# Cross-attention scores by quarters of the array, with the heads regrouped over three PSUM banks

**Trace summary.** One profiled execution on the slowest core, in us unless ns is written; L12 is line 12 of the kernel. 1 busy time (PEld: TensorE's weight loads), 2 busy tenths in 40 slices (PEclk: granted clock), 3 DMA queues, 4 the chain that ended last, 5 costly groups with the idle time before them and its releaser, 6 DMA issues. The chain is left out here.

```text
span 3243.3 us, 53378 instructions
## 1 busy us (share of the span) xinstructions
PE 2813.8 (87%) x18513; PEld 1724.1 (53%) x18545; DVE 1858.8 (57%) x4564; ACT 1582.8 (49%) x4328; POOL 678.3 (21%) x758
## 2 busy tenths in 40 slices
PE   8678988679999997779888999999998889969993
PEld 4635652435555554346556553455533355659992
DVE  5655765548788775858566642266423547843334
ACT  6325953237777774841346532155421539813330
POOL 3110030112212210112035620065300003311113
PEclk9878999789999999889999999999999989969996
DMA  1010020200000001000010010000000000241112
GB/s 72 2 19 1 2 86 0 72 1 2 2 2 2 1 13 52 1 14 2 17 41 1 1 64 0 7 1 1 4 26 14 7 23 2 80 174 36 36 33 83
DMA packets 36129, 80.63 MB, mean 25 GB/s; under 512 B 9089, under 2 KB 24530, under 8 KB 32050
## 3 DMA queue, kind: packets, MB, share of 16 engines
q1 hardware_dynamic: 30962, 64.68, 5.6%
q0 software_dynamic: 4368, 11.93, 1.3%
q10 hardware_dynamic: 560, 0.93, 0.1%
HBM read 63.18 MB, written 14.02 MB: 24 GB/s over the span
## 5 line engine op out<-in xcount | busy, mean ns | idle before, releaser
L2553 ACT ACTIVATE scores<-scores,min 128x128 f32<-128x128 f32 (+7 forms) x256 | 198.5, 775 | 87.0 <-DVE min L2536 82.8
L2534 DVE TENSOR_SCALAR zero_marks<-psum 128x128 f32<-128x128 f32 (+7 forms) x256 | 192.2, 751 | 67.3 <-PE psum L2466 65.5
L2536 DVE CUSTOM_DVE_ANT_0 scores<-psum,zero_marks 128x128 f32<-128x128 f32 (+7 forms) x256 | 194.1, 758 | 30.4 <-issue 1.6
L2473 PE MATMUL psum<-ident,scores 128*128 128x128 f32 x1152 | 172.9, 277 | 16.7 <-ACT probsT L2570 13.8
L2570 ACT ACTIVATE probsT<-psum 128x128 f32<-128x128 f32 (+7 forms) x256 | 163.0, 637 | 31.7 <-PE psum L2473 31.1
L3996 PE MATMUL psum<-Hn,W 128*128 128x512 f32 x384 | 169.7, 605 | 8.0 <-PEq L54 8.0
L1701 ACT ACTIVATE XT<-psum,early_weights 128x128 f32<-128x128 f32 x312 | 89.0, 368 | 175.3 <-PE psum L1621 175.3
L2473 PEld LDWEIGHTS psum<-ident,scores 128*128 128x128 f32 x1152 | 123.3, 141 | 55.9 <-issue 30.6
L1621 PE MATMUL psum<-early_weights,XT 128*128 128x128 f32 x1248 | 149.3, 278 | 1.5 <-DVE XT L1666 1.5
L1621 PEld LDWEIGHTS psum<-early_weights,XT 128*128 128x128 f32 x1248 | 144.5, 193 | 8.2 <-issue 5.4
L3844 POOL TENSOR_TENSOR probs<-probs,stat 128x512 f32<-128x512 f32 (+1 forms) x128 | 123.2, 986 | 101.0 <-DVE stat L3808 98.6
(11 more groups left out here) (635 smaller groups left out, 6704.1 us busy)
## 6 DMA issues: line engine op xcount, KB each, us to landing
W<-in_L3f_W SPq DMA_DIRECT2D x16, 1024.0 KB, 12.8
L3f_y_rows<-early_weights SPq DMA_DIRECT2D x39, 128.0 KB
early_weights<-in_L2f_Wqkv SPq DMA_DIRECT2D x2, 1536.0 KB
W<-in_L2f_W SPq DMA_DIRECT2D x2, 1536.0 KB
XT<-in_xT SPq DMA_DIRECT2D x1, 2048.0 KB, 7.6
Xtok<-in_xtok SPq DMA_DIRECT2D x1, 2048.0 KB
L0f_rows<-Xtok SPq DMA_DIRECT2D x4, 512.0 KB, 2.9
W<-in_L0f_W SPq DMA_DIRECT2D x2, 1024.0 KB
```

The costliest lines, as they stand in the source:

```text
L2473: ins = pe.transpose(turned[:, kt * P:(kt + 1) * P], Sc[:, i % ROT, kt * P:(kt + 1) * P], K.ident[:])
L2534: dve.tensor_scalar(zero[:, i % 2, 0:n], sc(i)[:, 0:n], 0.0, -NEG, ALU.is_equal, ALU.mult)
L2536: dve.tensor_tensor_reduce(Sc[:, i % ROT, 0:n], sc(i)[:, 0:n], zero[:, i % 2, 0:n], 1.0, -NEG, ALU.add, ALU.min, low[:, i % ROT:i % ROT + ...
L2553: act.activation(p, p, ACT.Exp, bias=low[:, i % ROT:i % ROT + 1], scale=-1.0, accum_out=sums[:, u % 2, h:h + 1]).then_inc(s["exp_done"], 1)
```

**Old kernel.**

| | before |
|---|---|
| median of 3 runs | 3248.57 us (3239.93 to 3249.87) |
| profiled execution, its own time | 3245.3 us |
| its span | 3243.3 us |
| granted TensorE clock, mean | 0.928 |
| busy: PE / DVE / ACT / POOL | 2813.8 / 1858.8 / 1582.8 / 678.3 us |
| layer 0 stage, 296.5 to 434.0 us: PE / DVE / ACT busy | 134.37 / 99.31 / 122.34 of 137.50 us, clock 0.98 |
| ALiBi stage, 2674.0 to 2812.5 us: PE / DVE / ACT busy | 133.81 / 111.33 / 131.57 of 138.50 us, clock 0.99 |

**Computes.**

```python
q = heads(x @ Wq + bq)                       # B, 16 heads, 1024, 16
k, v = heads(ctx @ Wk + bk), heads(ctx @ Wv + bv)   # B, 16 heads, 154, 16
scores = q @ k.T / sqrt(16)                  # layer 3: - slope[head] * |distance|
out = softmax(scores) @ v                    # B, 16 heads, 1024, 16
y = out.reshape(B, 1024, 256) @ Wo + bo
x = layernorm(x + y)
```

**Patch.** The scores of a step are made in five products instead of three. Three products with 32 rows each (a quarter of the array's rows: heads 0 and 1, 2 and 3, 4 and 5) write 308 columns to banks 0, 1 and 2; then two products with all 128 rows write head 6 behind the pair in bank 0 and head 7 behind the pair in bank 1, 154 columns each. The groups of heads by bank change with it, so the minima go in the order of banks 2, 0, 1, ScalarE takes the heads in the order 0, 1, 6, 2, 3, 7, 4, 5, and the twelve blocks of transposed probabilities are dealt to the banks in another order. The scores of a step now wait for both of VectorE's copies out of the banks before any product; before, only the last product waited for the second copy.

```diff
-GROUPS = ((0, 1, 2), (4, 5, 6), (3, 7))
+GROUPS = ((0, 1, 6), (2, 3, 7), (4, 5))
+TURN_BLOCKS = (0, 1, 2, 9, 3, 4, 5, 10, 6, 7, 8, 11)
...
                         q = QT[:, c, token(n):token(n) + P]
-                        keys = Kb[:, c, b, :].rearrange("p (h k) -> p h k", h=HPC)
                         if n >= 2:
-                            pe.wait_ge(s["probs_out"], 2 * (n - 2) + 1)
+                            pe.wait_ge(s["probs_out"], 2 * (n - 1))
                             pe.wait_ge(s["probs_out_act"], n - 1)
-                        for g, half in ((0, slice(0, 64)), (1, slice(64, P))):
-                            pe.matmul(sc(n, g)[:, 0:3 * CTX], q[half, :], keys[half, 4 * g:4 * g + 3, :], start=True, stop=True).then_inc(s["scored"], 1)
-                        if n >= 2:
-                            pe.wait_ge(s["probs_out"], 2 * (n - 2) + 2)
-                        pe.matmul(sc(n, 2)[:, 0:2 * CTX], q, keys[:, 3::4, :], start=True, stop=True).then_inc(s["scored"], 1)
+                        for g in range(3):
+                            own = slice(2 * HD * g, 2 * HD * (g + 1))
+                            ins = pe.matmul(sc(n, g)[:, 0:PK], q[own, :], Kb[own, c, b, g * PK:(g + 1) * PK], start=True, stop=True)
+                        ins.then_inc(s["scored"], 1)
+                        for g in range(2):
+                            pe.matmul(sc(n, g)[:, PK:PK + CTX], q, Kb[:, c, b, (6 + g) * CTX:(7 + g) * CTX], start=True, stop=True).then_inc(s["scored"], 1)
...
-                            pair, i = divmod(j, PKT)
+                            pair, i = divmod(TURN_BLOCKS[j], PKT)
...
-                        dve.wait_ge(s["scored"], 3 * n + g + 1)
+                        dve.wait_ge(s["scored"], 3 * n + (2, 3, 1)[g])
...
-                        if n + 1 < steps:
-                            for g in (0, 2, 1):
+                        if n + 1 < steps:
+                            for g in (2, 0, 1):
                                 minima(n + 1, g)
...
-                        for h in range(HPC):
-                            if h in (0, 3, 4):
-                                act.wait_ge(s["min_done"], 3 * n + {0: 1, 3: 2, 4: 3}[h])
+                        for m in range(HPC):
+                            g, i = divmod(m, 3)
+                            h = GROUPS[g][i]
+                            if i == 0:
+                                act.wait_ge(s["min_done"], 3 * n + (2, 3, 1)[g])
...
-                            if h in (3, 6, 7):
+                            if m in (2, 5, 7):
                                 last.then_inc(s["exp_done"], 1)
-                            if h == 2 and n >= 1:
+                            if m == 2 and n >= 1:
                                 probs_out(n - 1)
-                            if h == 3 and n >= 2:
+                            if m == 3 and n >= 2:
                                 recip_out(n - 2)
```

More of the change, by code:

```diff
@@ L815, in values @@
                                 own = slice(2 * HD * g, 2 * HD * (g + 1))
-                                last = pe.matmul(K.bank[6 + n % 2][own, 0:P], Vb[0:r, c, b, i, g, :], PT[0:r, n % 2, PKT * g + i, :],
+                                last = pe.matmul(K.bank[6 + n % 2][own, 0:P], Vb[0:r, c, b, i, g, :], PT[0:r, n % 2, TURN_BLOCKS.index(PKT * g + i), :],
                                                  start=(i == 0), stop=(i == PKT - 1), skip_group_check=True)
@@ L835, in minima @@
                         heads = GROUPS[g]
-                        dve.wait_ge(s["scored"], 3 * n + g + 1)
+                        dve.wait_ge(s["scored"], 3 * n + (2, 3, 1)[g])
                         if alibi:
-                            if g == 0 and n >= 2:
+                            if g == 2 and n >= 2:
                                 dve.wait_ge(s["turned"], 3 * (n - 1))
-                            if g == 0:
+                            if g == 2:
                                 dve.wait_ge(s["biased"], n // B + 1)
@@ L843, in minima @@
                                 ins = dve.tensor_tensor_reduce(probs(n)[:, h * CTX:(h + 1) * CTX], sc(n, g)[:, i * CTX:(i + 1) * CTX],
-                                                               bias_of[:, (n // B) % 2, h, :], 1.0, -NEG, ALU.add, ALU.min, st(n, 0)[:, h:h + 1])
+                                                               bias_of[:, (n // B) % 2, h, :], 1.0, -NEG, ALU.add, ALU.min, st(n, 0)[:, 3 * g + i:3 * g + i + 1])
                         else:
-                            if g == 0 and n >= 2:
+                            if g == 2 and n >= 2:
                                 dve.wait_ge(s["exp_done"], 3 * (n - 1))
-                            own = st(n, 0)[:, 4 * g:4 * g + 3] if g < 2 else st(n, 0)[:, 3::4]
-                            ins = dve.tensor_reduce(own, sc(n, g)[:, 0:len(heads) * CTX].rearrange("p (h k) -> p h k", h=len(heads)), AX, ALU.min)
+                            ins = dve.tensor_reduce(st(n, 0)[:, 3 * g:3 * g + len(heads)], sc(n, g)[:, 0:len(heads) * CTX].rearrange("p (h k) -> p h k", h=len(heads)), AX, ALU.min)
                         ins.then_inc(s["min_done"], 1)
@@ L898, in _ @@
                             act.wait_ge(s["recip_done"], n - 1)
-                        for h in range(HPC):
-                            if h in (0, 3, 4):
-                                act.wait_ge(s["min_done"], 3 * n + {0: 1, 3: 2, 4: 3}[h])
+                        for m in range(HPC):
[3 more added lines that the diff above has]
+                                act.wait_ge(s["min_done"], 3 * n + (2, 3, 1)[g])
                             p = probs(n)[:, h * CTX:(h + 1) * CTX]
-                            g, i = next((g, heads.index(h)) for g, heads in enumerate(GROUPS) if h in heads)
                             src = p if alibi else sc(n, g)[:, i * CTX:(i + 1) * CTX]
-                            last = act.activation(p, src, ACT.Exp, bias=st(n, 0)[:, h:h + 1], scale=-1.0, accum_out=st(n, 1)[:, h:h + 1])
-                            if h in (3, 6, 7):
+                            last = act.activation(p, src, ACT.Exp, bias=st(n, 0)[:, m:m + 1], scale=-1.0, accum_out=st(n, 1)[:, h:h + 1])
+                            if m in (2, 5, 7):
                                 last.then_inc(s["exp_done"], 1)
-                            if h == 2 and n >= 1:
+                            if m == 2 and n >= 1:
                                 probs_out(n - 1)
-                            if h == 3 and n >= 2:
+                            if m == 3 and n >= 2:
                                 recip_out(n - 2)
```

**Predicted.** TensorE was taken to bound the layer 0 stage and VectorE's copy loop the ALiBi stage. Gains of about 7 and 3 to 4 us sum to about 11 us, giving 3236 us, range 3226 to 3246 us.

**Effect.** New time over old: 0.9982, so close to no change.

The changed kernel takes 3241.03 us (median of 20 runs, 3237.15 to 3252.65) against 3247.81 us (20 runs of the kernel before, 3239.93 to 3251.57). The ratio is 0.9982, with a 95% interval of 0.9975 to 0.9988: 5.8 us less, 3.9 to 8.1 us (the two medians lie 6.8 us apart). The profiled execution took 3242.39 us, at a mean granted clock of 0.925.

The account below looks back on a forecast made before the run.

Parts of the forecast that it names:

- The layer 0 stage: First stage, TensorE setting the pace: score products take 1.39 for 1.60 us, 0.21 us less a step, about 7 us in all.
- VectorE's chain in the ALiBi stage: ALiBi stage: scores wait for both VectorE copies, a loop of about 0.82 + 3.20 + 0.05 = 4.07 us a step.
- The step that failed: ALiBi stage: a step about 0.11 us shorter, set by VectorE's loop, so 3 to 4 us gained in all.
- the remark that ScalarE would not allow much more: ALiBi stage: ScalarE, busy for 132 of 138 us, would not let the stage gain much more.
- The sum: Whole kernel: about 7 us from the first stage and 3 to 4 us from the ALiBi stage, about 11 us.
- a gain of over 0.3%: Whole kernel: faster by over 0.3%, chance 0.60; within 0.3% had 0.34, slower by over 0.3% 0.06.
- The way to a slower kernel: Both stages: quarter products 0.97 us, short ones 0.40 each; steps lose 0.17 and 0.14 us, 10 us in all, 3259 us.

**Why the prediction was partly wrong.**

**What moved the time.** The scores of a step became 0.25 us shorter on TensorE in both stages (0.72 + 0.63 us from start to start instead of 0.97 + 0.63, in the layer 0 stage). In the layer 0 stage TensorE sets the pace, so the step fell from 4.19 to 3.94 us and the stage from 132.2 to 124.9 us. In the ALiBi stage TensorE waits that time away, because ScalarE's copy of the transposed probabilities now releases it last: step 4.19 us, stage 132.5 us against 132.3 before. The whole took 3241.03 instead of 3247.81 us, ratio 0.9982 (0.9975 to 0.9988).

**The layer 0 stage: right.** The forecast was 0.72 us for the three quarter products, 0.67 us for the two short ones, 0.21 us less a step, and about 7 us for the stage. Measured: 0.72, 0.63, 0.24 (4.187 less 3.943) and 7.3 us. Three products with 32 rows do run at once: all three, of 308 columns each, took 0.72 us up to the next product, where one product of 308 columns with 128 rows took 0.63 us. That 0.72 us came out to the hundredth is in part luck: the forecast took 2.1 ns a column and some start-up as in the half-height products, but 462 columns at 2.1 ns are the whole 0.97 us of those and leave no start-up, and 308 columns are 0.65 us. The Trainium skill, "TensorEngine Tiling (Array Packing)", section Key Properties, says that different tiles can load weights and multiply in parallel, and that changing the tiling mode drains the engine. Both agree with this trace, the first by the 0.72 us: from the quarter products to the full ones the weight load waits 0.42 us and starts only with its product, at 364.08 us, while from the full ones to the transposes, also over the full array, the load starts 0.12 us ahead.

**VectorE's chain in the ALiBi stage: near, and not the one that counted.** The forecast was a chain of eight minima and two copies of 4.07 us, because the scores now wait for both copies. With ScalarE's copy moved two exponentials earlier the step was 4.10 us, and VectorE's second copy ended 0.06 us before the scores. With one minimum fewer on VectorE, but ScalarE's copy in its place, the step stayed at 4.19 us.

**The step that failed: ScalarE was read as a busy share.** The prediction gave the ALiBi stage a gain of 3 to 4 us, by a step of 4.07 us that VectorE's chain sets; the step stayed at 4.19 us and the stage gained nothing. Of ScalarE the prediction said only that 132 of 138 us busy would not allow much more. It did not follow ScalarE's chain from scores to scores: the minima that the first exponential needs, three exponentials, copy of bank 1, next scores. The change lengthens this chain. Before, ScalarE's first exponential needed bank 0 only, and began 1.99 us after the scores; now bank 2's minima go first and bank 0 is complete only with head 6 behind its pair, and it begins after 2.24 us. From there to the next scores it is 1.95 us, so the chain went from 3.96 us, hidden behind TensorE's 4.19, to 4.19 us. Three measurements bear it out. With ScalarE's copy two exponentials earlier the step fell to 4.10 us; with the copy earlier and one minimum fewer it fell to 4.04 us and no copy was waited for; and with one minimum fewer ahead of the first exponential that exponential came 0.03 us sooner, since head 6's product then held it, and the step became 0.03 us shorter. ScalarE's work as such was not the limit at 4.19 us, but it is the next one: at 4.04 us ScalarE was busy for 109.1 of 110 us and the transposes waited for its last exponential. So the remark that ScalarE would not allow much more held, and TensorE's 3.94 us were not reached even so. The Trainium skill, same page, section PSUM Bottleneck, warns that after a fourfold speedup of TensorE by tiling the copies out of PSUM may become the bottleneck. The ALiBi stage shows the like already after a fall of the scores from 1.60 to 1.35 us, with 0.18 us of waiting for ScalarE's copy in each step.

**The sum.** 11 us were forecast, 7 of them in the layer 0 stage; 5.8 us (3.9 to 8.1) were measured. The time lies in the range of 3226 to 3246 us, since that is wide enough to hold the layer 0 stage's gain alone, but 5 us above the likeliest time of 3236, and a gain of over 0.3%, given 0.60, did not come. With the change in the layer 0 stage alone the kernel took 3240.49 us, ratio 0.9977 (0.9966 to 0.9987), no worse than the changed kernel: no gain of the ALiBi stage's new form shows, as none shows in its steps. The way to a slower kernel, quarter products that take 0.97 us, did not happen.

**What stays open.** The 7.3 us are from one profile of each kernel; in both the granted clock stood at 0.50 for 3.2 us from the stage's first exponential on. In five other profiles with the changed layer 0 stage it stood there for 9.7 us and the stage took 127.3 us, which would be 4.9 us less than before; how often the kernel before begins so was not seen. Parts of the program that no edit touches differ from profile to profile as well: from the layer 0 stage's last exponential to the ALiBi stage's first it took 2246.3 us before, 259 of them at a granted clock of 0.50, and 2254.1 us after the change, with 277. So these two executions differ by 2.9 us in all (3245.3 and 3242.39 us), less than the stage's 7.3, and whether the change itself costs clock elsewhere is not shown. A step with bank 0 awaited without head 6 was not tried.

**What to carry to other kernels.**

When a piece of the pacing engine gets shorter, add up every chain from an iteration to the next (scores, minima, exponentials, copy, scores), engine by engine, with the new order of the work; the busy share of an engine shows its own work, and not how long its chain is. Regrouping moves the moment at which the first consumer may start: here 0.25 us at ScalarE ate 0.25 us at TensorE. Where two releases end together in the trace, the table of waits names both, and only moving one of them tells which holds.

**What the runs showed of the hardware that was not expected.**

The clock rose at different times in the layer 0 stage, with the same code too. In all eight profiles TensorE stood idle for some 4 us ahead of the stage, and in that pause, between 295.4 and 297.6 us, the granted clock fell to 0.50, the lower level of 1.2 GHz. TensorE worked again from 296.0 to 298.6 us on. The clock rose to 1.00, that is 2.4 GHz, between 302.2 and 304.0 us in three of them (the kernel before, the changed kernel and the one with the last minimum left out), 3.2 us after the stage's first exponential, and between 310.8 and 311.2 us in the other five, 9.7 us after it. Where it rose late, the changed stage took 127.3 instead of 124.9 us: 2.4 us, some two fifths of the whole gain. What decides between the two was not found.

A signal to TensorE took unequal times by the profile: where VectorE's copy was the last to end, the scores began 0.06 us after it, and where ScalarE's was, 0.15 us after it. So two copies which ended within 0.01 us of each other were not equal.
